# Second mixture of experts: four shared-expert batches ahead of the experts, rows added into four planes, and the weight splits moved to VectorE

### What does this kernel compute?

```python
xe = xp[buf_tok].reshape(E, cap, DIM)
h = jax.nn.silu(jnp.einsum('ecd,edh->ech', xe, w1)) * jnp.einsum('ecd,edh->ech', xe, w3)
out = jnp.einsum('ech,ehd->ecd', h, w2) * buf_w.reshape(E, cap, 1)
y = jnp.zeros((N + 1, DIM), x.dtype).at[buf_tok].add(out.reshape(E * cap, DIM))[:N]
z = jax.nn.silu(xf @ sw1) * (xf @ sw3) @ sw2
return (y + z).reshape(shape)
```

### Which lines change?

The shared expert's batches 0 to 3 now run ahead of expert 0, batches 4 to 7 behind expert 31 as before. The rows of an expert are no longer written but added in device memory (a scatter with an adding operation), into one of four planes: experts 0 to 15 alternate between planes 0 and 1, experts 16 to 31 between planes 2 and 3; a scatter still waits for the one of two experts before, which is the last that touched its plane. Planes 0 and 1 are loaded and added to the result tile by tile beside experts 24 to 31 and shortly behind them; planes 2 and 3 are loaded at the end, plane 2 as soon as the scatters of the even experts are done, six batches ahead where it was three. The subtraction for w1's low part goes from GpSimd to VectorE, and VectorE makes the splits of expert e ahead of the gating of e-1 and no longer behind it. VectorE computes the target rows with fewer instructions, and empty slots get a row number out of bounds, so that nothing is written for them. The first four experts' weights are issued ahead of the first slots.

```diff
-SPARES = 4
-ROWS1 = 1 + K1 * N + SPARES * CAP
+PLANES = 4
+HALF1 = E1 // 2
...
-def in_steps(engine, n, stages, unroll=2, first=1):
+def in_steps(engine, n, stages, unroll=2, first=1, late=(), late_from=0):
...
+    late_end = max([lag + m for lag, m, _ in late], default=0)
     def step(s, place):
         for lag, f in stages:
             if not isinstance(s, int) or 0 <= s - lag < n:
                 f(s - lag, (place - lag) % unroll)
...
-    with engine.Fori(0, last - first) as i:
-        for place in range(unroll):
-            step(i * unroll + unroll * first + place, place)
-    for s in range(unroll * last, n + most):
-        step(s, s % unroll)
+        if not isinstance(s, int) and place >= unroll or isinstance(s, int):
+            for lag, m, f in late:
+                if not isinstance(s, int) or 0 <= s - lag < m:
+                    f(s - lag, (place - lag) % unroll)
...
+    steps(0, unroll * first)
+    if late:
+        middle = min(lag for lag, _, _ in late) // unroll
+        with engine.Fori(0, middle - first) as i:
+            for place in range(unroll):
+                step(i * unroll + unroll * first + place, place)
+        steps(unroll * middle, unroll * late_from)
+        with engine.Fori(0, last - late_from) as i:
+            for place in range(unroll):
+                step(i * unroll + unroll * late_from + place, place + unroll)
...
+    steps(unroll * last, max(n + most, late_end))
...
-            nc.gpsimd.iota(c["token_i"][:, NT:], pattern=[[CAP, SPARES], [P, NS]], base=K1 * N + 1, channel_multiplier=1).then_inc(made, 1)
+            nc.gpsimd.iota(c["token_i"][:, NT:], pattern=[[2 * N, 2], [0, HALF1 // 2], [N, 2]], base=-1, channel_multiplier=0).then_inc(made, 1)
...
-    NZ = 3
+    NZ = 6
+    ADD_LAG, LOAD_LAG, LATE = 22, 24, 6
...
+    FIRST = 4
...
+    Z = [p.sb(f"expert_sums{n}", [P, 2, TB, D], fp32) for n in range(NZ)]
...
+    early = [p.sb(f"early_sums{u}", [P, 2, D], fp32) for u in (0, 1)]
+    early = [v[:] for v in early] + [F.zeros[:, u * 2 * D:(u + 1) * 2 * D].rearrange("p (k d) -> p k d", k=2) for u in (0, 1)]
...
-            in_steps(sp, E1, [(1, load_rows), (0, load_weights)], NB)
             for u in range(NB):
-                sp.wait_ge(row_sent[u], E1 // NB * ADDS)
+                load_weights(u, u)
+            for u in range(NB):
+                load_rows(u, u)
+            def load_early(t, u):
+                for v in range(NB):
+                    sp.wait_ge(row_sent[v], HALF1 // NB * ADDS)
+                sp.wait_ge(early_added, t + 1)
+                sp.dma_start(early[u], c["parts"][0:2 * N].rearrange("(k t p) d -> t p k d", k=2, p=P)[bass.ds(t, 1)]
+                             .rearrange("o p k d -> (o p) k d")).then_inc(early_loaded[u], 16)
+            in_steps(sp, E1, [(0, behind_first(load_weights)), (0, behind_first(load_rows))], NB, late=[(LOAD_LAG, NT, load_early)], late_from=LATE)
             sp.wait_ge(w1_low, E1 + NB)
             sp.wait_ge(w23_low, 2 * (E1 + NB))
...
+            def load_parts(b, k):
+                at = (2 + k) * N + b * S
+                sp.dma_start(Z[b % NZ][:, k], c["parts"][at:at + S].rearrange("(t p) d -> p t d", p=P)).then_inc(z_loaded[b], 16)
+            for k in (0, 1):
+                for u in (k, k + 2):
+                    sp.wait_ge(row_sent[u], E1 // NB * ADDS)
+                for b in range(NZ):
+                    load_parts(b, k)
...
                 sp.wait_ge(z_added, b + 1)
                 sp.dma_start(out[:, b * TB:(b + 1) * TB], X[:, b * TB:(b + 1) * TB]).then_inc(done, 16)
                 if b + NZ < B:
-                    load_parts(b + NZ)
+                    for k in (0, 1):
+                        load_parts(b + NZ, k)
...
-            def split(e, u):
-                pool.wait_ge(w_high, e * 2 + 1)
-                nc.gpsimd.tensor_tensor(upw[1][u % 2][:, 0], w[u][:, 0], upw[0][u % 2][:, 0].bitcast(fp32), ALU.subtract)\
-                    .then_inc(w1_low, 1)
             def add_rows(e, u):
-                pool.wait_ge(F.y_copied, e + 1 + 2)
+                pool.wait_ge(F.y_copied, e + FIRST + 1 + 2)
                 pool.wait_ge(meta, (e + 1 + NB) * METAS)
                 if not isinstance(e, int) or e > 1:
                     pool.wait_ge(row_sent[(u - 2) % NB], use_of(e - 2, (u - 2) % NB, NB) * ADDS + ADDS)
                 nc.gpsimd.tensor_tensor(hold[:, u:u + 1], one, one, ALU.mult).then_inc(y_freed, 1)
                 for s, (at, n) in enumerate(SLOT_TILES):
                     nc.gpsimd.indirect_dma_start(c["parts"], bass.IndirectOffsetOnAxis(ap=row[u][0:n, s:s + 1], axis=0),
-                                                 ys[u][0:n, s], None, bounds_check=ROWS1 - 1, oob_is_err=False)\
+                                                 ys[u][0:n, s], None, bounds_check=PLANES * N - 1, oob_is_err=False,
+                                                     compute_op=ALU.add)\
                         .then_inc(row_sent[u], 16)
-            in_steps(pool, E1, [(0, split), (3, add_rows)], NB, first=2)
+            in_steps(pool, E1, [(3, add_rows)], NB, first=2)
             for b in range(B):
-                pool.wait_ge(z_loaded[b], 16 * K1)
+                pool.wait_ge(z_loaded[b], 32)
                 z = Z[b % NZ]
-                for k in (0, 2):
-                    nc.gpsimd.tensor_tensor(z[:, k], z[:, k], z[:, k + 1], ALU.add).then_inc(z_paired, 1)
+                nc.gpsimd.tensor_tensor(z[:, 0], z[:, 0], z[:, 1], ALU.add).then_inc(z_paired, 1)
...
+            def shared(first, n):
+                for s in range(n + 2):
+                    if s < n:
+                        F.up(pe, first + s, s % 2, lambda part: F.shared_parts[part][:, 0:2], S)
+                    if s >= 2:
+                        F.down(pe, first + s - 2, s % 2, lambda part: F.shared_parts[part][:, 2], [(0, P), (P, P)])
+            pe.wait_ge(F.shared_low, 1)
+            shared(0, FIRST)
             in_steps(pe, E1, [(0, turn), (1, up), (2, down)], NB)
...
+            shared(E1 + FIRST, B - FIRST)
...
             def split(e, u):
                 dve.wait_ge(w_high, e * 2 + 1)
+                nc.vector.tensor_tensor(upw[1][u % 2][:, 0], w[u][:, 0], upw[0][u % 2][:, 0].bitcast(fp32), ALU.subtract)\
+                    .then_inc(w1_low, 1)
                 nc.vector.tensor_tensor(upw[1][u % 2][:, 1], w[u][:, 1], upw[0][u % 2][:, 1].bitcast(fp32), ALU.subtract)\
                     .then_inc(w23_low, 1)
                 dve.wait_ge(w_high, e * 2 + 2)
...
-                nc.vector.scalar_tensor_tensor(part[:], experts, expert, c["choice_row"][:], ALU.is_equal, ALU.mult).then_inc(meta, 1)
-                nc.vector.scalar_tensor_tensor(empty[:], token_in[:, :, 0], 0.0, c["spare"][:, u], ALU.is_equal, ALU.mult).then_inc(meta, 1)
+                nc.vector.scalar_tensor_tensor(empty[:], token_in[:, :, 0], 0.0, c["nowhere"][:], ALU.is_equal, ALU.mult).then_inc(meta, 1)
                 dve.wait_ge(meta, at + 1)
                 nc.vector.tensor_reduce(share[u][:], mine[:], AX.X, ALU.add).then_inc(meta, 1)
                 dve.wait_ge(meta, at + 2)
-                nc.vector.tensor_reduce(offset[:], part[:], AX.X, ALU.add).then_inc(meta, 1)
-                dve.wait_ge(meta, at + 3)
-                nc.vector.tensor_tensor(token[:], empty[:], token_in[:, :, 0], ALU.add).then_inc(meta, 1)
...
-            in_steps(dve, E1, [(0, lambda e, u: F.low_x(dve, e, u % 2, ps_x[:, :, 0:CAP], CAP)),
-                               (1, lambda e, u: F.gate(dve, e, u % 2, CAP)), (1, lambda e, u: F.low_gated(dve, e, u % 2, CAP)),
-                               (0, split), (1, weigh)], NB)
-            def add_shared(b):
-                dve.wait_ge(F.down_made, E1 + b + 1 + F.NB)
+                nc.vector.scalar_tensor_tensor(row[u][:], token_in[:, :, 0], c["plane_row"][:, bass.ds(e, 1)], empty[:], ALU.add, ALU.add)\
+                    .then_inc(meta, 1)
+            def add_early(t, u):
+                dve.wait_ge(early_loaded[u], use_of(t, u, NB) * 16 + 16)
+                at = X[:, bass.ds(t, 1), :].rearrange("p o d -> p (o d)")
+                if not isinstance(t, int) or t > 0:
+                    dve.wait_ge(early_added, t + NB)
+                nc.vector.tensor_tensor(early[u][:, 0], early[u][:, 0], early[u][:, 1], ALU.add).then_inc(early_first, 1)
+                dve.wait_ge(early_first, t + 1)
+                nc.vector.tensor_tensor(at, at, early[u][:, 0], ALU.add).then_inc(early_added, 1)
...
             def add_chosen(b):
-                dve.wait_ge(z_paired, 2 * b + 2)
+                dve.wait_ge(z_paired, b + 1)
                 at = slice(b * TB, (b + 1) * TB)
                 z = Z[b % NZ]
-                nc.vector.tensor_tensor(z[:, 0], z[:, 0], z[:, 2], ALU.add).then_inc(z_first, 1)
-                dve.wait_ge(F.y_copied, E1 + b + 3)
-                dve.wait_ge(z_first, b + 1)
+                dve.wait_ge(F.y_copied, E1 + max(b, FIRST) + 3)
```

(124 more changed lines are left out.)

### What did one profiled run look like?

The page is one execution under the profiler, slowest core; times in us unless marked ns, Lnnn a source line. Parts: engine busy times, 40 slices in busy tenths (PEclk is TensorE's granted clock), DMA queues, the critical chain, the costliest instruction groups (busy, mean ns, idle before and its releaser), DMA issues. The chain is left out here.

```text
span 1227.2 us, 23551 instructions
## 1 busy us (share of the span) xinstructions
PE 955.7 (78%) x6065; PEld 757.0 (62%) x6066; DVE 735.1 (60%) x2318; ACT 498.2 (41%) x1040; POOL 442.7 (36%) x567
## 2 busy tenths in 40 slices
PE   2948999998438999974847986988508999999883
PEld 2836776776315666653735764766306888888783
DVE  3555566675425676756927676686525666666554
ACT  1411444445204444431522643455205666666530
POOL 1030013322412444442411124144443666666633
PEclk9976999999758999996976998899658999999997
DMA  5887978885622333316886776572127666666165
GB/s 192 291 220 163 200 171 194 194 228 200 246 74 95 122 121 122 124 46 191 276 209 148 134 138 151 113 187 112 45 96 218 194 203 209 208 194 201 53 193 159
DMA packets 128853, 203.49 MB, mean 166 GB/s; under 512 B 15436, under 2 KB 93976, under 8 KB 125456
## 3 DMA queue, kind: packets, MB, share of 16 engines
q1 hardware_dynamic: 116464, 172.54, 51.1%
q0 software_dynamic: 10624, 27.80, 6.6%
q10 hardware_dynamic: 1696, 2.36, 0.6%
HBM read 109.98 MB, written 93.72 MB: 166 GB/s over the span
## 5 line engine op out<-in xcount | busy, mean ns | idle before, releaser
L910 DVE TENSOR_REDUCE neg_max<-ps_s 128x2 f32<-128x512 f32 x256 | 171.3, 686 | 89.5 <-PE ps_s L746 79.7
L1058 ACT ACTIVATE probs<-ps_p 128x512 f32<-128x512 f32 x256 | 150.6, 598 | 179.4 <-PE ps_p L774 175.4
L746 PE MATMUL ps_s<-k_stack,q_stack 65*128 65x256 f32 (+1 forms) x512 | 137.4, 369 | 28.0 <-DVE neg_max L910 16.0
L774 PE MATMUL ps_p<-q_stack,k_stack 128*128 128x256 f32 x512 | 127.4, 333 | 0.0
L746 PEld LDWEIGHTS ps_s<-k_stack,q_stack 65*128 65x128 f32 (+1 forms) x512 | 99.6, 218 | 39.1 <-DVE neg_max L910 21.1
L2239 POOL DMA_INDIRECT expert_parts<-ye,sum_row x96 | 105.4, 1098 | 25.2 <-issue 25.2
L774 PEld LDWEIGHTS ps_p<-q_stack,k_stack 128*128 128x128 f32 x512 | 101.2, 198 | 11.2
L1518 POOL DMA_INDIRECT slots_in<-m_xn,slot x96 | 94.8, 988 | 33.7 <-issue 33.7
L1749 ACT ACTIVATE ht<-ps_m0ht,m_ln 128x128 f32<-128x128 f32 x160 | 60.1, 456 | 87.7 <-PE ps_m0ht L1720 87.7
L1712 PE MATMUL ps_m0h<-m_w,xgt 128*128 x160 | 81.9, 636 | 6.2 <-ACT xgt L1742 5.1
L1279 POOL TENSOR_TENSOR m_rstd<-m_var,minus_half 128x2 f32<-128x2 f32 x16 | 11.5, 719 | 205.9 <-DVE m_var L1273 198.0
(11 more groups left out here) (281 smaller groups left out, 2469.0 us busy)
## 6 DMA issues: line engine op xcount, KB each, us to landing
m_w<-in_m_w SPq DMA_DIRECT2D x96, 256.0 KB, 3.6
slots_in<-zero_row SPq DMA_DIRECT2D x8, 2176.0 KB, 10.7
k_stack<-kd SPq DMA_DIRECT2D x96, 128.0 KB, 4.3
q_stack<-qd SPq DMA_DIRECT2D x96, 128.0 KB, 5.9
slots_in<-zero_row SPq DMA_DIRECT2D x40, 272.0 KB
xe<-slots_in SPq DMA_DIRECT2D x32, 272.0 KB, 2.7
kd<-k_parts SPq DMA_DIRECT2D x32, 256.0 KB, 2.6
vd<-v_ones SPq DMA_DIRECT2D x16, 512.0 KB, 3.8
```

Of the source, the lines that this page charges most:

```text
L746: last = nc.tensor.matmul(bank[:, qt], QS[u][0:rows, n, qt * P:(qt + 1) * P], KS[u][0:rows, n], start=not masked, stop=not masked or qt == ...
L774: last = nc.tensor.matmul(bank[:, kt], KS[u][:, h, kt * P:(kt + 1) * P], QS[u][:, h], start=in_rows and not masked, stop=not masked and in ...
L910: nc.vector.tensor_reduce(NMAX[u][:, :, n], ps_s[n % 2][:], AX.X, ALU.max, negate=True).then_inc(reduced, 1)
L1058: nc.scalar.activation(PT[:, h % NP], ps_p[h % 2][:], ACT.Exp).then_inc(probs_done, 1)
```

### What were the times without the change?

| Quantity | Value |
|---|---|
| Time before, median of 3 runs | 1225.18 us (1223.63 to 1231.5) |
| Profiled execution, its own time | 1228.97 us |
| Span of the profiled execution | 1227.2 us |
| TensorE matmul busy over the span | 955.7 us (78%) |
| VectorE busy over the span | 735.1 us (60%) |
| ScalarE busy over the span | 498.2 us (41%) |
| GpSimd busy over the span | 442.7 us (36%) |
| Mean granted TensorE clock | 0.898 |
| Last expert's lower product ends, about | 1161 us |

### Faster or slower?

Change in run time: -2.7%.

The changed kernel takes 1192.25 us (median of 4 runs, 1191.24 to 1192.79) where the kernel before took 1224.41 us in the same job: 0.9726 of it, with a 95% interval of 0.9687 to 0.9765. The profiled execution has a span of 1189.5 us.

A forecast was written before the change was run, and what follows sets the result against it. The prediction took TensorE to bound the kernel where the change acts. From 1225 us it took 22.8 for shared batches, added 7 for the start, took 6 for splits and added 2 for the end: 1205 us, range 1192 to 1221.

The forecast's parts named there:

- The splits: Within the experts: with splits ahead of the gating, TensorE's 7.9 us wait in 28 pieces should go; 6 us gained.
- Moving w1's split off GpSimd: On VectorE, busy 37 of 60 us within the experts: it gets the third subtraction; no separate size given.
- Four fewer shared batches behind the experts: TensorE's tail behind the experts: each shared batch costs 5.7 us there, so four fewer take 22.8 us off.
- What returns in the start: Ahead of the experts: shared batches delay the first transposes by 6 to 9 us, less earlier weights' saving; 7 us lost.
- The end: After the last shared product: eight VectorE sums and stores, plus early tiles; net 0 to 3 us lost, taken as 2.
- The early tiles: Behind the experts: the last four or five stand before the shared batches on VectorE, costing 3 us.
- the largest term of my sum: TensorE's tail behind the experts: four fewer shared batches there, 22.8 us gained.
- Adding in device memory: Expert scatters: adding must read its target, but costs nothing while landing within two experts' time, about 14 us.
- my strongest rival: Within the experts: slow adding scatters set the pace, 1.5 us more per expert, about 1253 us; slower by over 1%: 0.10.

### Why was the prediction right in direction and too small?

The kernel became 32.2 us faster by the medians (1224.41 to 1192.25) and 33.4 us in the traces from the last scatters of slots on, the part that the change touches; I had forecast 20 us (1205) with 1192 as the lower end. The main cause is in two halves. Subtracting all weights' low parts (the splits) on VectorE ahead of the gating, with nothing else changed, gave 17.6 us of the 33.4 (the kernel took 1209.68 us). The other 15.8 us came from the adding planes and the four shared batches ahead together: with the old planes the shared batches first gave nothing (1209.78 us), and with the planes but no batch first the kernel took 1204.71 us.

- **The splits: forecast 6 us, measured 17.6. This is the step that failed.** I took a little less than the 7.9 us that the profile puts on TensorE's wait for the last split (0.3 us in each of 28 pieces, all after 940 us) as the worth of the whole step. The mechanism was right and the term was too small in three places. Within the experts 11.5 us came (220.9 to 209.4). The distance of two experts' transposes fell from 7.18 to 6.84 us, so each wait of 0.28 us was worth 0.34; and two more waits before the same products, 1.5 us in all, stood in the trace as "issue", 1.21 of them at the last expert, where VectorE's subtraction ended at 1151.54 us and TensorE began at 1151.64. In the start, ahead of the window that I had read, 5.1 us came: 2.4 were the slots' loads no longer queued behind weights that waited for GpSimd's last scatter, and 2.7 stand around a stop of TensorE of 2.40 us until a split behind the first gating. The last 1.0 us came behind the experts, and no run shows why. The chain of the kernel before shows what set the pace there: start, duration, what.

```profile
964.19 0.69 DVE m_w_low L2319
964.88 0.12 issue
965.00 1.13 PE ps_m1a L2072 x6
...
967.89 0.90 PE ps_m1b L2072 x6
968.81 0.45 ACT silu L2104
969.28 0.50 DVE gated L2124
969.81 0.75 ACT gated_high L2110
...
971.32 0.69 DVE m_w_low L2319
```

It is a ring of 7.13 us through three engines: split, upper products, SiLU, gating, rounding, and then the next split, because VectorE made that split behind the gating. TensorE's own work per expert is 6.84 us. With all splits put back behind the gating in the changed kernel the ring was longer, each expert took 7.76 us and the gain was gone (1226.12 us).
- **Moving w1's split off GpSimd: forecast only as load on VectorE.** It goes with the order. With that split back on GpSimd and the order kept, the experts take 15.3 us more (1210.52 us). GpSimd then waits for nothing: three adding scatters of 5.3 us together, their gaps and the subtraction of 1.3 us fill a step of 7.46 us, which is also the distance of two experts in the middle of that run. What the order alone is worth with the writing scatters of the kernel before, 1.10 us each and not 1.77, was not run, so the 17.6 us are not split between order and engine. In the same run the two engines subtract at the same time, which takes VectorE 2.63 us instead of 0.69. The kernel before had the collision only at the start, first with VectorE's subtraction of 1.75 us beside GpSimd's of 1.76; its usual order kept them apart. The Trainium skill, page "SBUF — State Buffer", section "SBUF: two separate sides", says that VectorE and GpSimd share a pair of ports to SBUF, the memory on the chip, which the instruction that starts first holds to its end while the other stands still, and that a VectorE operation with two inputs in SBUF takes part in it against a GpSimd operation that reads SBUF. The trace agrees in part: in the run with the split back on GpSimd, GpSimd's subtraction ends at 1004.78 us and VectorE's at 1005.34, so 0.56 of its own 0.69 us lie behind; but by the records VectorE's began first, at 1002.70 against 1002.99 us.
- **Four fewer shared batches behind the experts: forecast 22.8 us, right.** That stretch shortened by 23.6 us with the planes and 21.5 without.
- **What returns in the start: forecast 7 us less what the earlier weights save, measured 7.8 in the changed kernel.** The stretch from the last scatters to the first lower product took 39.2 us, and 31.4 with the splits alone. Of the 7.8 us the shared batches cost 4.4 (7.4 with the old planes), the mechanism of the forecast. The other 3.4 us are there without a shared batch too (34.8 us with the planes and no batch first): the last scatter of slots then takes 5.22 us to land instead of 2.37, while twelve weight loads are under way. So the earlier weights saved nothing there; that they cost those 3.4 us is likely and was not tested alone.
- **The end: forecast 2 us lost, with 3 us for the early tiles in it; measured 0.9 us gained.** The early tiles are the parts of planes 0 and 1 that VectorE adds around the last experts. They cost 2.7 us, right (with no batch first the shared batches take 52.7 us, with the splits alone 50.0); but the end after the last shared product shrank from 16.4 to 12.8 us. I had also not seen how much hung on this term: with shared batches first and the old planes the end took 31.4 us, in a chain of four loads, two GpSimd sums and a store for a batch, and the 21.5 us off TensorE's tail bought nothing. The planes are what makes the largest term of my sum count.
- **Adding in device memory, my strongest rival at 1253 us, did not come.** The median landing rose from 3.6 to 4.6 us, far under the two experts' time (13.7 us) that a scatter has, and the experts take 209.4 us with adding and with writing scatters alike. On GpSimd a scatter got dearer, 1.71 us instead of 1.10; three per expert, with w1's split gone, leave that engine busy for 147.8 of 190 us within the experts.

That 1192.25 us still lie at the lower end of the range is not the sum's merit. The splits gave 11.6 us more than forecast and the end 2.9 more (0.9 us are counted in both); the tail's gain and the start's cost were each 0.8 us larger than forecast and cancel.

### What carries over to other kernels?

When an engine that is not the bottleneck ends a short wait of the bottleneck in every step, look for a ring through it, and count what the wait costs over the whole stage: here 7.9 us stood in one row, but the experts gained 11.5, and a stop of 2.4 us in the first step lay ahead of the window that was read. The same work put later in the ring costs it again. Moving work ahead of an idle stretch pays only if what runs beside the shortened tail can also end sooner, so price the tail's loads and sums with TensorE taken away. And look where a credit, the count that permits a load, is given: one that stands behind other work of its engine can hold back loads that have nothing to do with it (here the first weights were issued 12.2 us after the instruction ahead of the last scatters of slots, and 0.6 us after it once the credit had moved).

### What was not expected of the hardware?

A VectorE subtraction of 128x512 with both inputs in SBUF went from 0.69 to 2.63 us when GpSimd ran one of its own at the same time; GpSimd's record grew from 1.29 to 1.79 us, of which 0.47 overlap the record of the scatter before. An indirect scatter with an addition keeps GpSimd 1.71 us where a writing one keeps it 1.10, and lands 1.0 us later (4.6 against 3.6, medians). The last scatter of slots took 5.22 us to land with twelve weight loads under way, and 2.37 with three. The hold ahead of the changed stage moved by up to 9 us between kernels that share the code before it; no run here shows why.
